# Attention pooling over 512 rows: 56 of a core's 64 rows pooled on VectorE and 8 through turned weights, where it was 48 and 16

**Profiler page.** How to read it: one execution, slowest core, us unless ns; L and a number is a source line. 1 busy time by engine, 2 the same in 40 slices (tenths; PEclk the granted TensorE clock), 3 DMA queues, 4 the chain that set the end, 5 groups by cost and what they waited for, 6 DMA issues and landing times.

```text
span 52.6 us, 1495 instructions; the slowest of 8 cores (51.5 to 52.6 us)
## 1 busy us (share of the span) xinstructions
PE 45.1 (86%) x550; PEld 33.9 (64%) x550; DVE 34.3 (65%) x168; ACT 26.2 (50%) x76; POOL 27.4 (52%) x36
## 2 busy tenths in 40 slices
PE   2999669799999949999999899999999995497800
PEld 0335369598769928956697796659956694384600
DVE  3009759999942986949759594983548879423330
ACT  0380029989304991990079589205980946007000
POOL 5119659995299999999898999900000000000000
PEclk9999999999999999999999999999999999999999
DMA  0499799899999999999797888740000000010000
GB/s 0 116 256 100 242 313 304 258 326 338 329 370 321 353 302 380 318 331 293 155 184 172 202 202 185 192 112 23 0 0 0 0 0 0 0 30 1 2 1 3
DMA packets 2770, 8.83 MB, mean 168 GB/s; under 512 B 419, under 2 KB 1452, under 8 KB 2508
## 3 DMA queue, kind: packets, MB, share of 16 engines
q1 hardware_dynamic: 2474, 8.50, 56.5%
q10 hardware_dynamic: 290, 0.24, 1.8%
HBM read 8.71 MB, written 0.03 MB: 166 GB/s over the span
## 4 chain that ended last, share of the span: by engine, by line
PE 51%; DVE 18%; POOL 10%; issue 7%; DMA 6%; ACT 3%; DVEq 0%; POOLq 0%
PE h_bank L493 24%; PE s_bank L537 10%; PE s_bank L547 9%; DMA first<-first_in 6%; POOL w_eff L251 5%; DVE less L376 5%; PE w_banks L574 4%; DVE product L398 4%; POOL w_eff L247 4%; DVE parts L379 3%; ACT exps L307 2%; DVE neg_score L368 2%; PE w_banks L493 2%; DVE y_turned L416 1%; PE s_bank L603 1%
## 5 line engine op out<-in xcount | busy, mean ns | idle before, releaser
L493 PE MATMUL h_bank<-x,w_eff 128*128 128x200 f32 x118 | 22.5, 340 | 0.0
L294 ACT ACTIVATE relu<-h_bank,bias 128x200 f32<-128x200 f32 x59 | 20.1, 426 | 2.6 <-PE h_bank L493 2.6
L493 PEld LDWEIGHTS h_bank<-x,w_eff 128*128 128x128 f32 x118 | 19.7, 190 | 2.2 <-issue 2.1
L398 DVE CUSTOM_DVE_ANT_0 product<-w_banks,x 128x200 f32<-128x200 f32 x48 | 14.0, 355 | 0.0
L251 POOL TENSOR_TENSOR w_eff<-w_eff,first 128x512 f32<-128x512 f32 x10 | 12.8, 1279 | 0.8
L247 POOL TENSOR_TENSOR w_eff<-first 128x512 f32<-128x512 f32 x10 | 10.4, 1040 | 2.2 <-DMA first<-first_in 2.2
L352 DVE SCALAR_TENSOR_TENSOR w_eff<-first,w_banks 128x128 f32<-128x128 f32 x24 | 6.6, 338 | 2.8 <-ACT w_banks L325 2.8
L537 PE MATMUL s_bank<-x,x_weights 128*12 128x200 f32 x128 | 6.4, 334 | 1.3 <-DVE relu L461 1.3
L547 PE MATMUL s_bank<-relu,relu_weights 128*12 128x200 f32 x128 | 6.4, 333 | 0.0
L307 ACT ACTIVATE exps<-neg_score,neg_max 128x200 f32<-128x200 f32 x3 | 1.4, 462 | 8.7 <-DVE neg_max L368 8.7
L537 PEld LDWEIGHTS s_bank<-x,x_weights 128*12 128x12 f32 x128 | 3.3, 92 | 3.0 <-issue 1.9
(11 more groups left out here) (49 smaller groups left out, 29.5 us busy)
## 6 DMA issues: line engine op xcount, KB each, us to landing
x<-x_in SPq DMA_DIRECT2D x2, 1600.0 KB, 18.2
x_tok<-x_tok_in SPq DMA_DIRECT2D x2, 884.0 KB
x<-x_in SPq DMA_DIRECT2D x4, 400.0 KB, 7.7
x<-x_in SPq DMA_DIRECT2D x1, 800.0 KB, 10.5
x<-x_in SPq DMA_DIRECT2D x3, 200.0 KB, 5.7
x<-x_in SPq DMA_DIRECT2D x2, 100.0 KB, 3.1
first<-first_in ACTq DMA_DIRECT2D x1, 160.0 KB, 2.9
mask<-mask_in SPq DMA_DIRECT2D x1, 100.0 KB, 7.4
```

The lines of the kernel that those rows point to most:

```text
L294: done = nc.scalar.activation(relu[:, row, :], hidden_of(row), ACT.Relu, bias=bias[:, row:row + 1])
L398: done = nc.vector.tensor_tensor_reduce(product[:, r * QUAD + g, :], places[:, r, g, 0:TOKENS], x[:, row, :], scale=1.0, scalar=0.0, op0=A ...
L493: done = nc.tensor.matmul(hidden_of(row), w_eff[:, row, :], x[:, row, :], start=True, stop=True)
```

**Old kernel.**

| | us |
|---|---|
| median of 3 runs | 55.31 (54.64 to 59.7) |
| the profiled execution, its own time | 54.44 |
| its span, slowest core (all: 51.5 to 52.6) | 52.6 |
| PE busy | 45.1 (86%) |
| VectorE (DVE) busy | 34.3 (65%) |
| ScalarE (ACT) busy | 26.2 (50%) |
| GpSimd (POOL) busy | 27.4 (52%) |

**Reference program.**

```python
cand_exp = jnp.broadcast_to(candidate[:, None, :], transformer_out.shape)
att_input = jnp.concatenate([transformer_out, cand_exp, transformer_out * cand_exp], axis=-1)
h = att_input @ W1 + b1                    # (512, 200, 128)
h = jnp.where(h >= 0, h, a * h)
scores = (h @ W2 + b2)[..., 0]
scores = jnp.where(mask, scores, -jnp.inf)
weights = jax.nn.softmax(scores, axis=-1)
return jnp.einsum('bt,btd->bd', weights, transformer_out)
```

**Modification.** SPREAD_GROUPS goes from 3 to 4: the fourth group (rows 48 to 55) is cut, spread and summed on VectorE like the first three, which makes a seventh half, and only the last group's 8 rows are turned; x_tok shrinks from 16 rows to 8 and comes in one transfer. The dots on x of each group are taken out of the block of dots and stand earlier in TensorE's program: half of the first group's ahead of quad 2, those of the others ahead of a spread of the group before. The last row's hidden layer no longer goes to s_bank with its relu on VectorE, but to the usual bank with the relu on ScalarE. The matmul for the bias stands behind the third pair of rows, where it stood behind the first.

```diff
--- before.py
+++ after.py
@@ -19,7 +19,7 @@
 
 
 GROUP_QUADS = [4, 4, 4, 2, 2]
-SPREAD_GROUPS = 3
+SPREAD_GROUPS = 4
 BLOCKS = QUADS // PLACES
 BLOCK_ROWS = PLACES * QUAD
 GROUPS = len(GROUP_QUADS)
@@ -38,7 +38,7 @@
 PART_TOKENS = TOKENS // CHUNKS
 TOK_PARTITIONS = 104
 TOK_WORDS = -(-TURNED_ROWS * (D + 1) // P) * P
-TOK_PIECES = 2
+TOK_PIECES = 1
 D_ONE = D + 1
 PAIR = 2
 PAIRS = ROWS // PAIR
@@ -47,6 +47,7 @@
 EARLY_PAIRS = H_BANKS + 2
 W_HALF = TOKENS + 1
 WARM_UPS = 10
+BIAS_BEHIND_PAIR = 2
 
 POOL_QUADS = [2, 4, 6, 7, 9, 10, 11, 13, 14, 15]
 DVE_QUADS = [q for q in range(QUADS) if q not in POOL_QUADS]
@@ -155,8 +156,6 @@
 
         def hidden_of(row):
             pair, i = divmod(row, PAIR)
-            if row == ROWS - 1:
-                return s_bank[:, 0:TOKENS]
             return hidden_bank(pair)[:, i * TOKENS:(i + 1) * TOKENS]
 
         def dot_weights(row):
@@ -199,7 +198,6 @@
         w1a_copied, built, pool_scaled, pool_built = (
             sem("w1a_copied"), sem("built"), sem("pool_scaled"), sem("pool_built"))
         h_ready, relu_ready = sem("h_ready"), sem("relu_ready")
-        last_h_ready, last_relu_ready = sem("last_h_ready"), sem("last_relu_ready")
         scores_ready, max_ready, exp_ready = sem("scores_ready"), sem("max_ready"), sem("exp_ready")
         less_ready, parts_ready = sem("less_ready"), sem("parts_ready")
         spread, totals_read, weights_used = sem("spread"), sem("totals_read"), sem("weights_used")
@@ -223,10 +221,9 @@
                 sp.dma_start(x_tok[:, :, piece], x_tok_in[:, :, piece]).then_inc(x_tok_loaded, 16)
             sp.wait_ge(y_ready, 1)
             sp.dma_start(out, y[:, :]).then_inc(stored, 16)
-            for k in range(SPREAD_GROUPS, GROUPS):
-                slots = slots_of(k)
-                sp.wait_ge(rows_scaled[k], GROUP_QUADS[k])
-                sp.dma_start(out_turned[:, slots, :], y_turned[0:P:QUADRANT, slots, :]).then_inc(turned_stored, 16)
+            slots = slots_of(GROUPS - 1)
+            sp.wait_ge(rows_scaled[GROUPS - 1], GROUP_QUADS[GROUPS - 1])
+            sp.dma_start(out_turned[:, slots, :], y_turned[0:P:QUADRANT, slots, :]).then_inc(turned_stored, 16)
             sp.wait_ge(stored, 16)
             sp.wait_ge(turned_stored, 16 * (GROUPS - SPREAD_GROUPS))
 
@@ -290,7 +287,7 @@
             def relus(quad):
                 for pair in range(quad * QUAD_PAIRS, (quad + 1) * QUAD_PAIRS):
                     act.wait_ge(h_ready, pair + 1)
-                    for row in range(pair * PAIR, min((pair + 1) * PAIR, ROWS - 1)):
+                    for row in range(pair * PAIR, (pair + 1) * PAIR):
                         done = nc.scalar.activation(relu[:, row, :],
                                                     hidden_of(row), ACT.Relu,
                                                     bias=bias[:, row:row + 1])
@@ -311,12 +308,12 @@
                     nc.scalar.activation(exps[:, k % 2, 0:TOKENS], neg_score[:, k % 2, :], ACT.Exp, scale=-1.0,
                                          bias=neg_max[:, k % 2:k % 2 + 1]).then_inc(exp_ready, 1)
 
-            def scale_rows(k):
-                start = slots_of(k).start
-                act.wait_ge(inv_ready, start + GROUP_QUADS[k])
-                for r in range(GROUP_QUADS[k]):
-                    nc.scalar.activation(y_turned[:, start + r, :], summed_ps(k, r)[:, 0:D], ACT.Copy,
-                                         scale=inv_turned[:, start + r:start + r + 1]).then_inc(rows_scaled[k], 1)
+            def scale_rows(k, quads):
+                for r in quads:
+                    slot = slots_of(k).start + r
+                    act.wait_ge(inv_ready, slot + 1)
+                    nc.scalar.activation(y_turned[:, slot, :], summed_ps(k, r)[:, 0:D], ACT.Copy,
+                                         scale=inv_turned[:, slot:slot + 1]).then_inc(rows_scaled[k], 1)
 
             act.dma_start(first[:, :], first_in).then_inc(first_loaded, 16)
             act.dma_start(w2_row[:, :], w2_row_in).then_inc(w2_row_loaded, 16)
@@ -338,11 +335,11 @@
             exps_of(2)
             relus(12)
             relus(13)
+            relus(14)
             exps_of(3)
-            relus(14)
             relus(15)
             exps_of(4)
-            scale_rows(3)
+            scale_rows(4, range(0, 1))
 
 
         @block.vector
@@ -410,11 +407,12 @@
                 dve.wait_ge(rows_summed, slot + 1)
                 nc.vector.reciprocal(inv_turned[:, slot:slot + 1], summed_ps(k, r)[:, D:D_ONE]).then_inc(inv_ready, 1)
 
-            def scale_rows(k, r):
-                slot = slots_of(k).start + r
-                dve.wait_ge(inv_ready, slot + 1)
-                nc.vector.tensor_scalar(y_turned[:, slot, :], summed_ps(k, r)[:, 0:D], inv_turned[:, slot:slot + 1],
-                                        None, ALU.mult).then_inc(rows_scaled[k], 1)
+            def scale_rows(k, quads):
+                for r in quads:
+                    slot = slots_of(k).start + r
+                    dve.wait_ge(inv_ready, slot + 1)
+                    nc.vector.tensor_scalar(y_turned[:, slot, :], summed_ps(k, r)[:, 0:D],
+                                            inv_turned[:, slot:slot + 1], None, ALU.mult).then_inc(rows_scaled[k], 1)
 
             nc.vector.memset(zeros[:, :], 0.0).then_inc(zeros_set, 1)
             nc.vector.memset(ones[:, :], 1.0).then_inc(ones_set, 1)
@@ -446,30 +444,32 @@
             dve.wait_ge(const_summed, 1)
             nc.vector.tensor_scalar(row_const[:, :], const_ps, of("b2"), None, ALU.add).then_inc(const_ready, 1)
             build_w(12)
-            for k in range(SPREAD_GROUPS):
+            for k in range(3):
                 mask_and_max(k)
                 cut(k)
                 invert_totals(2 * k)
                 weighted_sums(2 * k, range(0, 2))
-                if k == SPREAD_GROUPS - 1:
+                if k == 2:
                     mask_and_max(3)
                 weighted_sums(2 * k, range(2, QUAD))
                 invert_totals(2 * k + 1)
-                weighted_sums(2 * k + 1)
-            copy_turned(3)
-            dve.wait_ge(last_h_ready, 1)
-            nc.vector.tensor_scalar(relu[:, ROWS - 1, :], hidden_of(ROWS - 1), bias[:, ROWS - 1:ROWS], 0.0, ALU.add,
-                                    ALU.max).then_inc(last_relu_ready, 1)
+                if k < 2:
+                    weighted_sums(2 * k + 1)
+            weighted_sums(5, range(0, 2))
+            cut(3)
+            weighted_sums(5, range(2, QUAD))
+            invert_totals(6)
+            weighted_sums(6, range(0, 1))
+            mask_and_max(4)
+            weighted_sums(6, range(1, 3))
+            copy_turned(4)
+            weighted_sums(6, range(3, QUAD))
             dve.wait_ge(weights_used, len(HALVES) * QUAD)
             dve.wait_ge(totals_read, len(HALVES))
             nc.vector.tensor_tensor(y[:, :], weighted[:, :], inv_total[:, :], ALU.mult).then_inc(y_ready, 1)
-            mask_and_max(4)
-            for r in range(GROUP_QUADS[3]):
-                invert(3, r)
-            copy_turned(4)
             for r in range(GROUP_QUADS[4]):
                 invert(4, r)
-                scale_rows(4, r)
+            scale_rows(4, range(1, GROUP_QUADS[4]))
 
 
         @block.tensor
@@ -486,17 +486,13 @@
                         row = pair * PAIR + i
                         if row in X_STARTS:
                             pe.wait_ge(x_loaded[X_STARTS.index(row)], 16)
-                        if row == ROWS - 1:
-                            pe.wait_ge(max_ready, GROUPS - 1)
                         if quad in DVE_QUADS:
                             pe.wait_ge(built, DVE_QUADS.index(quad) * QUAD + row % QUAD + 1)
                         done = nc.tensor.matmul(hidden_of(row), w_eff[:, row, :], x[:, row, :], start=True, stop=True)
-                        if row == ROWS - 1:
-                            done.then_inc(last_h_ready, 1)
-                        elif i == PAIR - 1 or row == ROWS - 2:
-                            done.then_inc(h_ready, 1)
+                    done.then_inc(h_ready, 1)
                     if pair == 0:
                         row_of_w2()
+                    if pair == BIAS_BEHIND_PAIR:
                         bias_of_rows()
 
             def row_of_w2():
@@ -529,11 +525,11 @@
                     pe.wait_ge(bias_ready, 1)
                 elif quads.start == 0:
                     pe.wait_ge(max_ready, k)
-                if k == GROUPS - 1:
-                    pe.wait_ge(last_relu_ready, 1)
                 for r in quads:
                     for g in range(QUAD):
                         row = row_of(k, r, g)
+                        if k > 0 and row in X_STARTS:
+                            pe.wait_ge(x_loaded[X_STARTS.index(row)], 16)
                         nc.tensor.matmul(scores(k, g), dot_weights(row), x[:, row, :],
                                          start=(r == 0), stop=False)
 
@@ -549,11 +545,6 @@
```

(38 more changed lines are left out.)

**Outcome.** Change in run time: +4.0%.

The changed kernel is slower: 1.040 times the kernel before, 95% interval 1.023 to 1.058. Its median was 57.28 us (57.01 to 58.84, 4 runs); that of the kernel before in these runs, 57.51 us (54.64 to 60.13), holds disturbed executions, which the ratio leaves out. In the later runs the kernel before took 55.44 and 55.55 us. The profiled execution took 57.13 us, where it was 54.44, and every core is longer: spans of 53.9 to 55.3 us, where they were 51.5 to 52.6.

A forecast was written before the change was run, and what follows sets the result against it. TensorE, nearly gapless from about 10 to 44 us, was the bound, then VectorE's tail. Of 1.8 us gained, 1.5 counted: 55.3 less 1.5 is 53.8, set at 53.7 us for early gaps; 52.9 to 54.9 in 8 of 10 cases.

The forecast's parts named there:

- By the third group's dots TensorE is 1.5 to 1.9 us ahead: TensorE up to the third group's dots: filled early waits were to put it 1.5 to 1.9 us ahead.
- The first group was to be 0.7 us sooner: First group's scores: some 0.7 us sooner, with the bias matmul later and 16 dots on x ahead of quad 2.
- The wait of 0.74 us for the first parts: TensorE's wait for the first group's parts: the second group's 32 dots were to fill it, worth another 0.7 us.
- the third group's last half: Point at about 32.3 us after which the prediction laid VectorE's tail out in order.
- The tail turns on VectorE, with 3.4 us more work: Tail: VectorE becomes the path, with 8 more products (2.3 us), a cut of 0.87 and a reciprocal of 0.2.
- the wait of 1.27 us for the last relu: End of the kernel: TensorE's 1.27 us wait for the last row's relu was to go.
- the 1.8 us that the tail was to gain: Tail: last scaling over at 48.7 us against 50.51, 1.8 us less, of which 1.5 us was counted.
- the last maximum was forecast at 45.5 us: Tail on VectorE: the last group's maximum at about 45.5 us, where it stood at 47.08.
- 1.07 us of turned sums leave TensorE: End of the kernel: 1.07 us of turned sums were to leave TensorE.
- The store of y as a possible end: Kernel's end: the larger store of y starts at about 48.1 us, takes some 3 us and may set the end.
- The way to the other side: VectorE's tail: 3.4 us of added work lands there, waits absorb the early lead, end at 55.8 us; slower given 0.05.

**Why the prediction was wrong.**

The forecast was 53.7 us, about 3% faster; the change made the kernel 4.0% slower (2.3 to 5.8%). The main cause is the new order of TensorE's program, the dots on x moved ahead of the spreads (a spread is the step that copies a half's exponentials over all partitions for VectorE). The second cause is TensorE's clock, which falls to half in the last microseconds. With 56 rows spread, the old order back and the clock held up by matmuls on zeros, the kernel took 1.000 of the time before (0.994 to 1.007). With the new order and the clock held it took 1.021 (1.017 to 1.024), so the order is worth some 2%; with the old order and the clock left alone 1.016 (1.009 to 1.022), so the clock is worth some 1.5%. That last figure rests on two runs of the kernel without the added matmuls.

- **"By the third group's dots TensorE is 1.5 to 1.9 us ahead": the step that failed.** On the slowest profiled cores TensorE went on behind these dots at 35.43 us, against 35.45 before: no lead at all. Behind the second group's dots it had still been 0.65 us ahead (25.27 against 25.92 us).
  - The first group was to be 0.7 us sooner and was 0.16 (16.10 against 16.26 us, mean of the cores), which is less than the cores of one kernel differ by. The 16 dots moved ahead of quad 2 did not land in a wait. The bias and the fourth pair of rows came first, the latter after 0.63 us of waiting for x; then the dots ran from 9.83 us and quad 2, which had started at 9.87, started at 10.63. What had been taken from behind quad 3 was paid ahead of quad 2.
  - The wait of 0.74 us for the first parts was indeed filled, but TensorE then waited 0.57 us for a relu, up to 28.14 us, a wait that did not exist before.
- **The scores that came sooner were not taken sooner: what the prediction overlooked in the middle of the kernel.** It laid VectorE out in order only from about 32.3 us on, which it called the third group's last half (at 32.31 us stood, before, the spread of the second group's last half); for the second and third groups it took the lead of TensorE for a lead of the kernel. In the changed kernel, moved dots make two changes at once: the spread of a half starts later (20.31 in place of 19.60 us), and less of TensorE's work, 1.5 us of dots on relu instead of 2.9 us of all dots, lies between the second spread and the end of the scores. VectorE's eight products of that half take 2.3 us, so they used to be over when the scores came and now are not. The maximum stands behind them: 26.41 us, when TensorE had been through with the scores since 25.35. The exponential waits for the maximum, the relus stand behind the exponential on ScalarE, and TensorE's next pair waits for a relu. The distances from the first maximum to the second and on to the third grew from 9.60 and 9.42 us (means of the cores) to 10.26 and 10.16, and the kernel with only these dots moved showed the very same 10.26 and 10.16 and ran 1.0% slower than before (0.3 to 1.8%). That is less than the 1.4 us by which the means grew: the core that was slowest before had 10.04 and 9.52 us already. With the maximum put in front of the last four products the distances fell to 9.37 and 9.33, under the means of before, and the kernel ran about 2% faster than the changed one.
  - The Trainium skill, "TensorE: Matmul & The Clock Gate", section "Architectural detail: the array is 16× 32×32, not 1× 128×128", says that ScalarE's and VectorE's queues are strictly first in, first out. The trace agrees: VectorE did all eight products, with the scores waiting for 1.1 us.
- **The fourth group lost another 0.7 us (5.38 against 4.67 us), also by order.** TensorE stood for 0.60 us before the fifth spread and for 0.37 us in the dots on relu, because quad 13 no longer filled the first wait and its relus came too late for the second. With the old order, 4.67 us came back. With quad 13 alone put back ahead of these dots it was 5.14 us and the time stayed at 57.2 us. With quad 13 in its old place and the fourth group's 16 dots on x back behind the fifth spread it was 4.58 us, though the third maximum was as late as in the changed kernel and quad 13 waited the same 0.57 us for a relu. So this loss is not a consequence of the late third maximum. It is the same mechanism once more: 16 dots ahead of a spread made the spread start 0.8 us later, with four products between it and the fourth maximum.
- **"The tail turns on VectorE, with 3.4 us more work": right in what it does, harmless in what it costs.** From the fourth to the last maximum it took 6.63 us against 6.73, with the added cut and two of the 8 added products in it. What went from this stretch (the first turn, the wait of 1.27 us for the last relu) and what came (the cut, the last spread with its waits, two products) balance. The other six products stand behind the last maximum, and there they cost nothing: with the clock held, the way from there to the end took 3.42 us against 3.43. But the 1.8 us that the tail was to gain was to come from an early start that never was: the last maximum was forecast at 45.5 us and stood at 48.58, against 47.08 before.
- **"1.07 us of turned sums leave TensorE": worth nothing.** Before, they stood in the wait for the last maximum and its exponential, from 46.73 us on, and TensorE then waited only 0.20 us more. Without them it waited 1.09 us, and the last turn started 0.92 us behind the last maximum in both kernels.
- **The store of y as a possible end: wrong, but harmless.** It was issued at 51.39 us and took 1.5 us, where it was counted at some 3 (3.1 before); the store of the turned rows, the last, was issued at 53.20.
- **The clock was missing from the sum: a term put at nothing without a reason.** The granted clock was full up to about 49 us, and half, 1.2 of 2.4 GHz, behind it on the slowest core; before that fall TensorE had been busy for 1.41 of the 2 us from 46 on, and then idle for 1.09 us ahead of the last turn. The 16 matmuls of turned sums of a quad took 1.09 us in place of 0.65 and 0.62, the turn ahead of them 0.83 in place of 0.52. The way from the last maximum to the end grew from 3.43 us to between 3.41 and 4.59, depending on the core, and the time is that of the last core. In the kernel before, and in the kernel with early dots and 48 rows spread, the turned sums of eight more rows stand around the last maximum (1.07 us from 46.73 on before, with TensorE busy for 1.80 of the 2 us from 46 on), and no core was late there (3.43 to 3.44 us). In every kernel with 56 rows spread and no added matmuls some cores were. A wait alone does not bring the fall: before, TensorE waited 1.27 us ahead of 45.38 us, longer than the 1.09, and on all eight cores the clock stayed full until the last sums were done.
  - The Trainium skill, "TensorE: Matmul & The Clock Gate", section "What's actually happening", has the clock gate go by how busy TensorE has lately been, between 1.2 and 2.4 GHz. The traces agree: with five matmuls on zeros added in the two waits, the clock stayed full on all cores until the sums were done.
- **The way to the other side that the prediction named** was a tail of VectorE in fixed order that absorbs the early lead, ending at 55.8 us. VectorE's fixed order was indeed part of what cost, but in the groups ahead of the tail, where for the second and third a cheap move undoes it, and not through the 3.4 us of added work.

For the profiled execution the sum closes. From the slowest core before to the slowest after, the end of the last scaling moved from 50.51 to 53.17 us, that is 2.66: 0.03 up to the first maximum, 0.22 and 0.64 to the second and third, 0.71 to the fourth, 0.10 back to the fifth, and 1.16 behind it, by the clock.

Not settled: what the last row's relu on ScalarE was worth by itself, since it was not undone alone; whether it is the idle 1.09 us or the thin stretch ahead of it that lets the clock fall, as the added matmuls were put into both; and whether early dots can gain at all. The kernel for that, with the maxima ahead of the last products, the fourth group in its old order and the clock held, was not run.

**What to carry to other kernels.**

Work moved ahead on a busy engine is a gain only if it lands in a wait, and only if the engine that takes the result is free when it comes: before moving it, read from the trace what the receiver does at the new time, and what the move pushes back. When an early result is to be used, move its consumer in the other engine's program too; here the maximum put ahead of four products was worth 1.7 us between the first and the third maximum, of which 0.4 went again in the fourth group, where nothing had been moved to match. Ask also what the moved work now stands ahead of: 16 dots ahead of the fifth spread cost 0.6 us. And when work leaves TensorE near the end, look at the granted clock of the stretch that remains: here each of the last two small groups of matmuls took 0.4 to 0.5 us more.

**What the runs showed of the hardware.**

On the slowest core of the changed kernel TensorE was busy for 1.41 of the 2 us from 46 us on and then idle for 1.09 us, and the clock was at half by the next matmuls; that so short a wait can come with a fall was not expected. The other cores had the same busy time (1.41 or 1.42 us) and the same wait of 1.09 us, and yet the clock fell at other times: on one 0.2 us later, on four 1.4 to 1.9 us later, during the last sums, and on two at their end or behind. Five added 128x512 matmuls on zeros, 0.60 and 0.83 us of busy time in two waits, held it on all eight cores, and made the way from the last maximum to the end equal on all of them, to 0.01 us.

The clock also fell at the start, on six cores of three kernels, during a wait of 1.35 to 1.91 us for a load or up to 1.5 us behind it, and was back by about 13 us; these cores took their first scores at 17.62 to 18.43 us, the latest of all. In the kernel with only the dots moved, core 0 and core 7 waited as long for x. On core 0 the clock fell to half and the next eight matmuls took 2.92 us; on core 7 it stayed full and they took 1.62:

```profile
7.43 2.92 PE L493 MATMUL h_bank<-x,w_eff 128*128 128x200 f32 x8 [1.49 <-DMA x<-x_in]
```

```profile
7.87 1.62 PE L493 MATMUL h_bank<-x,w_eff 128*128 128x200 f32 x8 [1.46 <-DMA x<-x_in]
```

Their first maxima stood at 18.03 and 16.64 us.
